# Attention scheduled in steps of one whole batch instead of eight heads

**Profiler page.** How to read it: one execution, slowest core, us unless ns; L and a number is a source line. 1 busy time by engine, 2 the same in 40 slices (tenths; PEclk the granted TensorE clock), 3 DMA queues, 4 the chain that set the end, 5 groups by cost and what they waited for, 6 DMA issues and landing times.

```text
span 617.1 us, 17985 instructions
## 1 busy us (share of the span) xinstructions
PE 575.5 (93%) x5099; PEld 501.0 (81%) x5100; DVE 451.7 (73%) x1400; ACT 433.8 (70%) x1630; POOL 288.4 (47%) x573
## 2 busy tenths in 40 slices
PE   2899999999999999999999999999768999999991
PEld 2788988988898898989889898988657887788870
DVE  2797787887878788787878878786853666666676
ACT  1588788887878778787877878787833656555550
POOL 4184436353352535335253533534334655557762
PEclk9999999999999999999999999999976999999996
DMA  7060000000000000000000020000021332254476
GB/s 223 21 172 18 2 19 20 22 23 19 26 18 17 17 21 15 24 26 17 17 17 17 17 60 9 17 0 18 7 64 46 88 84 73 73 142 99 118 282 188
DMA packets 41195, 33.29 MB, mean 54 GB/s; under 512 B 5304, under 2 KB 37184, under 8 KB 41152
## 3 DMA queue, kind: packets, MB, share of 16 engines
q1 hardware_dynamic: 30864, 17.43, 11.1%
q0 software_dynamic: 4608, 9.51, 4.6%
q10 hardware_dynamic: 5680, 5.84, 2.9%
HBM read 19.03 MB, written 13.73 MB: 53 GB/s over the span
## 4 chain that ended last, share of the span: by engine, by line
PE 89%; DVE 5%; DMA 2%; issue 2%; ACT 1%; POOL 1%; POOLq 0%; SPq 0%; DVEq 0%; ACTq 0%
PE m L1005 10%; PE sa L980 10%; PE pj L936 10%; PE pj L897 10%; PE m L992 9%; PE pj L898 7%; PE pj L899 7%; PE pj L1103 5%; PE sa L897 2%; PE sb L897 2%; PE m L1078 2%; PE sb L899 2%; PE sa L899 1%; PE sa L898 1%; PE sb L898 1%
## 5 line engine op out<-in xcount | busy, mean ns | idle before, releaser
L683 POOL DMA_INDIRECT results<-p_buf,places x80 | 77.8, 973 | 47.6 <-issue 27.1
L733 ACT ACTIVATE p_buf<-sa,neg_maxa 128x128 f32<-128x128 f32 x256 | 94.1, 392 | 0.0
L743 ACT COPY pT_buf<-m 128x512 f32<-128x512 f32 x128 | 69.2, 600 | 33.2 <-PE m L992 33.2
L733 ACT ACTIVATE p_buf<-sb,neg_maxb 128x128 f32<-128x128 f32 x256 | 91.7, 375 | 0.0
L539 POOL TENSOR_SCALAR ve<-mv 128x1 f32<-128x1 f32 (+1 forms) x48 | 20.2, 421 | 149.0 <-DVE mv L1277 138.6
L627 POOL DMA_INDIRECT sorted_rows<-rows,slot x64 | 66.2, 1035 | 31.7 <-issue 18.9
L980 PE MATMUL sa<-qkT 64*128 64x128 f32 x512 | 73.9, 285 | 0.0
L980 PE MATMUL sb<-qkT 64*128 64x128 f32 x512 | 73.9, 285 | 0.0
L1005 PE MATMUL m<-pT_buf,v 128*64 128x128 f32 x1024 | 70.9, 281 | 1.6 <-ACT pT_buf L743 1.6
L936 PE MATMUL pj<-woT,oT 128*128 128x128 f32 x512 | 67.4, 287 | 2.3 <-ACT oT L747 2.3
L980 PEld LDWEIGHTS sa<-qkT 64*128 64x128 f32 x512 | 61.7, 187 | 9.0 <-issue 2.9
(11 more groups left out here) (200 smaller groups left out, 1590.2 us busy)
## 6 DMA issues: line engine op xcount, KB each, us to landing
xt<-sorted_rows SPq DMA_DIRECT2D x64, 65.0 KB, 1.9
qkT<-results ACTq DMA_DIRECT2D x7, 512.0 KB, 5.5
x_in<-in_x SPq DMA_DIRECT2D x16, 128.0 KB, 2.2
c_in<-in_ctx SPq DMA_DIRECT2D x16, 128.0 KB, 2.3
out<-qkT ACTq DMA_DIRECT2D x8, 256.0 KB, 2.6
results<-p_buf,places POOLq DMA_INDIRECT x80, 2.3
sorted_rows<-pad_rows SPq DMA_DIRECT2D x2, 520.0 KB, 5.2
sorted_rows<-pad_rows SPq DMA_DIRECT2D x16, 65.0 KB
```

Source lines behind the costliest of these rows:

```text
L683: nc.gpsimd.indirect_dma_start(results, bass.IndirectOffsetOnAxis(places[:, r:r + 1], axis=0), y[:, r, :], None)\
L733: op = nc.scalar.activation(p_buf[:, c, m % PRING, i * P:(i + 1) * P], s_ps[m % 2][c][:, i * P:(i + 1) * P], ACT.Exp, bias=neg_max[c][:, m ...
L743: nc.scalar.copy(pT_buf[:, c, :], mixed(j, c)[:, :]).then_inc(probsT_ready[c], 1)
```

**Timings so far.**

| what | value |
|---|---|
| median of 3 runs | 620.61 us (620.24 to 621.08) |
| the profiled execution | 618.94 us, span 617.1 us |
| TensorE (PE) busy | 575.5 us, 93% |
| VectorE (DVE) busy | 451.7 us, 73% |
| ScalarE (ACT) busy | 433.8 us, 70% |
| GpSimd (POOL) busy | 288.4 us, 47% |
| the chain that ended last | PE 89%, DVE 5%, DMA 2%, issue 2% |

**Computes.**

```python
def attention(query, key, value, Wq, Wk, Wv, Wo, bo):       # 16 heads of 64
    qh = (query @ Wq.T).reshape(b, q, N_HEAD, D_HIDDEN) * scaling
    kh = (key @ Wk.T).reshape(b, k, N_HEAD, D_HIDDEN)
    vh = (value @ Wv.T).reshape(b, k, N_HEAD, D_HIDDEN)
    attn = softmax(einsum('bqhd,bkhd->bhqk', qh, kh))
    out = einsum('bhqk,bkhd->bqhd', attn, vh).reshape(b, q, N_HEAD * D_HIDDEN)
    return out @ Wo.T + bo

def ffn(x, router_w, w_gate, w_up, w_down):                  # 8 experts, top 2
    logits = xt @ router_w.T
    topk_vals, topk_idx = top_k(logits, 2)
    g = sigmoid(topk_vals);  g = g / (g.sum(-1, keepdims=True) + 1e-10)
    for e in range(8):
        ge = sum(where(topk_idx == e, g, 0), -1)
        out += ge[:, None] * ((silu(xt @ w_gate[e]) * (xt @ w_up[e])) @ w_down[e])

# x and ctx_1024: [32, 128, 128] float32; w_gate, w_up: [8, 128, 256]
x = x + tanh(g_xattn) * attention(layernorm(x), ctx_1024, ctx_1024, Wq, Wk, Wv, Wo, bo)
x = x + tanh(g_ffn) * ffn(layernorm(x), router_w, w_gate, w_up, w_down)
```

**Modification.** A step is now a whole batch of sixteen heads, and a body has four steps. TensorE turns the probabilities in four groups of four heads, each followed by one projection fill (slots A to D), then computes the sixteen heads of scores of the batch two ahead, the sixteen heads of values, two value projections with the turned row of the batch before between them, and the output projection. X2T and the logits leave the alternating fills: they use the two banks m0 and m1, which also hold the turned probabilities and the values, with semaphores of their own. The ring of probability buffers stays four octets, pT_buf doubles, and ScalarE holds back the last five exponentials of a batch (HELD = 11) to the next step. The choice of experts (`select`) and the count of a unit move into the same step as the RK fill that reads the count; GpSimd does `count_unit` ahead of `root_x2` in every second step. In the last body the plan of the expert tiles stands in the second and third of its four steps (before: the sixth to eighth of eight), and the last RK fill behind the last output projection.

```diff
@@ -27,14 +27,13 @@
 BU = 2
 BB = UB * BU
 OB = 2
-US = UB * OB
-STEPS = BU * US
+STEPS = BB
 NBODY = B // BB
 NOCT = B * OB
 NUNIT = B // UB
-AHEAD_SCORES = 3
-AHEAD_EXP = 2
-PRING = 4
+AHEAD = 2
+PRING = 2 * OB
+HELD = 11
 
 K = 2
...
@@ -69,33 +68,24 @@
 
 
 
-    us, q = divmod(j, US)
-    slots = {"A": [], "B": [], "C": []}
-    if q % 2 == 1 and not (first and j < OB):
-        slots["B"].append(("X2T", 0, j // OB - 1))
-    ahead = {
-        0: {"A": [("QK", 2), ("QK", 3)], "C": [("QK", 4), ("QK", 5)]},
-        1: {"A": [("QK", 6)], "C": [("QK", 7)]},
-        2: {"A": [("V", 0), ("XT", 0)], "B": [("V", 1)], "C": [("V", 2), ("V", 3)]},
-        3: {"A": [("QK", 0)], "C": [("QK", 1)]},
-    }[q]
-    for s, parts in ahead.items():
-        for name, part in parts:
-            unit = us + 2 if q == 3 or name == "XT" else us + 1
-            if not (last and unit >= BU):
-                slots[s].append((name, part, unit))
-    if q == 3 and not (first and us == 0):
-        slots["B"].append(("RK", 0, us - 1))
-    if first and j == 0:
-        slots["B"].append(("V", 2, 0))
-    if first and j == 1:
-        slots["B"].append(("V", 3, 0))
-    if last and j == US:
-        slots["A"].append(("CT", 0, 0))
-    if q % 2 == 1:
-        slots["C"].append(("WO", 0, j // OB))
-    if q % 2 == 1 and not (first and j < OB):
-        slots["C"].append(("LG", 0, j // OB - 1))
+    us, q = divmod(j, UB)
+    slots = {s: [] for s in "ABCDEFGH"}
+    unit = us + 1 + q
+    if not (last and unit >= BU):
+        for i, s in enumerate("ABCD"):
+            slots[s].append(("QK", i + 4 * (1 - q), unit))
+    if q == 0 and not last:
+        slots["E"].append(("XT", 0, us + 2))
+    if q == 1 and not (first and us == 0 or last and us == BU - 1):
+        slots["E"].append(("RK", 0, us - 1))
+    if last and j == 1:
+        slots["E"].append(("CT", 0, 0))
+    if not (last and us + 1 >= BU):
+        for i, s in enumerate("FG"):
+            slots[s].append(("V", i + 2 * q, us + 1))
+    slots["H"].append(("WO", 0, j))
+    if last and j == STEPS - 1:
+        slots["H"].append(("RK", 0, us - 1))
     return slots
 
...
             def body(bd):
                 for j in range(STEPS):
-                    us, q = divmod(j, US)
-                    if bd.first and j + 2 < E:
-                        split_expert(j + 2)
-                    if j % OB == 0 and not (bd.first and j == 0):
-                        root_x2(bd.batch(j // OB - 1))
+                    us, q = divmod(j, UB)
+                    if bd.first and j == 0:
+                        root_x(2)
+                    if bd.first:
+                        for e in range(2 * j + 2, min(2 * j + 4, E)):
+                            split_expert(e)
+                    if q == 1 and not (bd.first and us == 0):
+                        count_unit(bd.unit(us - 1), (us + 1) % BU)
+                    if not (bd.first and j == 0):
+                        root_x2(bd.batch(j - 1))
+                    if q == 1 and not (bd.last or bd.ending and us == 1):
+                        root_x(bd.unit(us + 3))
+                    if q == 0 and not bd.first:
+                        address_unit(bd.unit(us - 2), us, None if bd.second else 16 * K * (bd.it - 1))
+                    if not bd.first:
+                        scatter_batch(us, q)
                     if q == 1 and not bd.last:
-                        root_x(bd.unit(us + 2))
-                    if q == 0 and not bd.first:
-                        address_unit(bd.unit(us - 2), us, None if bd.second else 16 * UB * K * (bd.it - 1))
-                        scatter_batch(us, 0)
-                    if q == 1 and not bd.first:
-                        scatter_batch(us, 1)
-                    if q == 2 and not (bd.first and us == 0):
-                        count_unit(bd.unit(us - 1), (us + 1) % BU)
-                    if q == 3 and not bd.last:
                         residual(bd.unit(us + 2), us, 16 * bd.it + 32)
 
             for e in range(2):
                 split_expert(e)
             body(FIRST)
             body(SECOND)
-            with pool.Fori(2, NBODY - 1) as it:
+            with pool.Fori(2, NBODY - 2) as it:
                 body(Body(it))
+            body(ENDING)
             body(LAST)
...
-                elif name == "X2T":
-                    nc.scalar.copy(x2T[:, :], fill_ps[f.bank][:, 0:P]).then_inc(pj_moved[f.bank], 1)
-
-            def exps(n, m, heads, early=False):
+
+            def move_x2(b, bank):
+
+                act.wait_ge(x2_turned, b + 1)
+                nc.scalar.copy(x2T[:, :], bank[:, 0:P]).then_inc(x2T_ready, 1)
+
+            def exps(b, j, heads, early=False):
 
 
                 for h in heads:
-                    c, i = divmod(h, 4)
+                    o, c, i = h // 8, h // 4 % 2, h % 4
+                    n, place = OB * b + o, (OB * j + o) % PRING
                     if i == 0:
                         if not early:
                             act.wait_ge(transposed[c], n - (PRING - 1))
                         act.wait_ge(max_ready[c], n + 1)
-                    op = nc.scalar.activation(p_buf[:, c, m % PRING, i * P:(i + 1) * P], s_ps[m % 2][c][:, i * P:(i + 1) * P],
-                                              ACT.Exp, bias=neg_max[c][:, m % 2, i:i + 1], scale=1.0,
-                                              accum_out=sums[c][:, m % PRING, i:i + 1])
+                    op = nc.scalar.activation(p_buf[:, c, place, i * P:(i + 1) * P], s_ps[o][c][:, i * P:(i + 1) * P],
+                                              ACT.Exp, bias=neg_max[c][:, o, i:i + 1], scale=1.0,
+                                              accum_out=sums[c][:, place, i:i + 1])
                     if i == 3:
                         op.then_inc(exp_ready[c], 1)
 
-            def move_turned(n, j, c, early=False):
-                act.wait_ge(transposed[c], n + 1)
+            def move_turned(b, o, c, early=False):
+                act.wait_ge(transposed[c], OB * b + o + 1)
                 if not early:
-                    act.wait_ge(pv_done, n)
-                nc.scalar.copy(pT_buf[:, c, :], mixed(j, c)[:, :]).then_inc(probsT_ready[c], 1)
-
-            def move_values(n, j):
-                act.wait_ge(pv_done, n + 1)
-                nc.scalar.copy(oT[:, j % OB, :], mixed(j, 2)[:, :]).then_inc(oT_ready, 1)
+                    act.wait_ge(pv_done, OB * b)
+                nc.scalar.copy(pT_buf[:, o, c, :], m_ps[c][:, :]).then_inc(probsT_ready[c], 1)
+
+            def move_values(b, o):
+                act.wait_ge(pv_done, OB * b + o + 1)
+                nc.scalar.copy(oT[:, o, :], m_ps[o][:, :]).then_inc(oT_ready, 1)
 
             def gate_exps(u, us):
...
             def body(bd):
                 for j in range(STEPS):
-                    n = bd.octet(j)
-                    more = not (bd.last and j + AHEAD_EXP >= STEPS)
-                    early = bd.first and j + AHEAD_EXP < PRING
+                    n = bd.batch(j)
+                    us, q = divmod(j, UB)
 
                     def run(s):
                         for name, part, ref, f in bd.slot(j, s):
-                            move(name, part, f, ref, s)
-
-                    def exp_some(a, b):
-                        if more:
-                            exps(n + AHEAD_EXP, j + AHEAD_EXP, range(a, b), early)
-
-                    then = (5, 4, 6, 4)[j % US]
-                    exp_some(0, 1)
-                    for c in range(2):
-                        move_turned(n, j, c, early=bd.first and j == 0)
+                            move(name, part, f, ref)
+
+                    def exp_next(a, b):
+                        if not (bd.last and j + 1 >= STEPS):
+                            exps(n + 1, j + 1, range(HELD + a, HELD + b), bd.first and j == 0)
+
+                    def exp_new(a, b):
+                        if not (bd.last and j + AHEAD >= STEPS):
+                            exps(n + AHEAD, j + AHEAD, range(a, b))
+
+                    early = bd.first and j == 0
+                    move_turned(n, 0, 0, early)
                     run("A")
-                    exp_some(1, then)
+                    exp_next(0, 1)
+                    move_turned(n, 0, 1, early)
                     run("B")
-                    move_values(n, j)
+                    exp_next(1, 2)
+                    move_turned(n, 1, 0, early)
                     run("C")
-                    exp_some(then, 8)
-                    if j % US == 2 and not (bd.first and j < US):
-                        gate_exps(bd.unit(j // US - 1), (j // US + 1) % BU)
+                    exp_next(2, 3)
+                    move_turned(n, 1, 1, early)
+                    run("D")
+                    exp_next(3, 16 - HELD)
+                    run("E")
+                    exp_new(0, 3)
+                    move_values(n, 0)
+                    exp_new(3, 5)
+                    move_values(n, 1)
+                    run("F")
```

(241 more changed lines are left out.)

150 lines of the change are left out of this document (80 added, 70 removed).

**Estimate beforehand.** The prediction took TensorE, without idle time, to set the time in attention. From 620.6 us it added 8 for the chain and took off 5 at the end, 623.6; it predicted 623 us, between 611 and 637.

**After the run.** Run time went up by 1.1%.

The change took 626.06 us (624.84 to 627.45, 4 runs) against 620.42 us before: ratio 1.0111, interval [1.0083, 1.0138], 0.8 to 1.4% slower. The profiled execution has a span of 623.0 us, 5.9 us more than before. The mean granted clock differs a little from one execution of a kernel to the next, and these 5.9 us compare one at 0.976 before with one at 0.983 after; the change's two executions at 0.978 took 627.26 and 627.45 us.

What follows compares the result with a forecast made beforehand.

Steps and rivals of the forecast that it cites:

- The chain through count and root: Every second step: select, count, root and norm ahead of VectorE's maxima cost 14 units about 1 us each, taken as +8 us.
- Steady work within 0.2 us per batch, no idle time to remove: Steady attention: every matmul stays, TensorE has no idle time, so work per batch stays within 0.2 us.
- The opening: Stretch up to the first batch's sum; the prediction gave it no term of its own in its sum.
- The end, forecast at -5 us: After the last but one output projection: plan earlier, RK last, so the expert stage starts some 5 us earlier.
- the 7.8 us: Before the change, TensorE stands still 7.8 us behind VectorE's plan and the count, ahead of the last RK matmul.
- the later scatter: Last scatter of early rows moves to the last batch, behind count and root, limiting the end's gain to some 5 us.
- The other side: VectorE's lead hides the chain in all units, only the end counts: 614 us; chance of faster 0.40.

**Why the prediction was right, and where it was wrong.**

It forecast 623 us, slower, within 611 to 637; the time was 626.06 us against 620.42. The direction was right, and so was one of its two mechanisms, the longer chain on VectorE and GpSimd. That the sum came out near is luck: it put +8 us on steady attention, nothing on the opening and -5 on the end, and the profiles have +0.4, +8.4 and -2.9.

**The main cause.** In every second step (a step is a batch, two are a unit) the choice of experts, GpSimd's count and its inverse root now stand in one chain ahead of VectorE's normalized row, projection copy and maxima. VectorE waited 34.5 us for this root between 120 and 410 us, where its waits for a root made 8.8 us before. ScalarE's copies came late, and TensorE lost 1.4 us per unit at the ends of its value projections, which is as much as its own matmuls had come to save. With the choice and the count moved to the end of the step and the rank matmul to the next step, and nothing else, the kernel took 620.50 us, ratio 1.0012 to the kernel before instead of 1.0111: by the ratios, 6.1 of the 6.9 us of loss came back (the profiled spans differ by 4.0 us), and steady attention took 373.1 us, against 377.2 before the change and 377.6 with it. With the chain moved but the rank matmul behind the output projection nothing came back, 626.89 us, since TensorE then waited for a bank. So the chain eats what the change gives in steady attention, and the loss that is left over is the opening, with nothing to pay for it.

**The chain through count and root, priced at 1 us per unit and +8 us in all: right in mechanism, wrong in net.** The prediction had the row normalized some 8.5 us into the step and the values' copy at 11.7. The trace has the root's end at 5.9 and the copy at 9.2 us behind the sum that opens VectorE's step, since the root followed the count at once. TensorE also came sooner, so the waits were there, 12.1 us in 290 listed for TensorE, which had none before. The net loss of steady attention, however, was 0.4 us from the sum of batch 0 to that of batch 28, not 8.

**"Steady work within 0.2 us per batch, no idle time to remove": this step failed.** It took the time in which TensorE is busy for the price of the matmuls. The same matmuls took 0.7 us less per batch: per unit, scores 4.37 to 4.01 us and values 4.10 to 3.79, each now in one run per batch instead of two; the turned row 0.42 to 0.10, and turns 3.34 to 2.96, of which a part went to the projections behind them. The starts of the runs show it, the busy time does not. The Trainium skill, page Trainium Kernel Development and Optimization, section Best Practices, says to judge TensorE's distance to its limit by other measures than the matmuls' busy share, and the trace agrees: a stretch busy for 289.95 of 290 us before still had 1.4 us per unit of 27 to give.

**The opening was left out of the sum: this step failed.** The sum that adds the first batch's attention to its residual comes at 57.64 instead of 49.25 us, 8.4 us later. Of these, 3.2 us are work done ahead and spared at the end (two value projections at 0.81, turned inputs 0.53, eight heads of scores 1.0, from their times in a unit). 2.4 us are one wait of TensorE for the normalized input of unit 2, which the first step now needs; with that layer norm made ahead of the step the kernel took 622.26 us, ratio 1.0061, 3.1 us less by the ratios. Five shorter waits for VectorE and ScalarE make 2.3 us, against 1.1 before. The rest, 1.6 us, stays open.

**The end, forecast at -5 us: this step failed, though its sign held.** The prediction took the 7.8 us between the output projection of the last batch but one and the last rank matmul, 450.88 to 458.72 us before the change, for a stand of TensorE, because the chain that ended last runs over VectorE and GpSimd there. TensorE was busy for 3.8 of them, with turns and values. These are the windows of the kernel before, then those of the kernel after (us, then busy time of PE, PEld, DVE, ACT and POOL, granted clock, DMA share, GB/s):

```profile
450.88:458.72 7.84, 3.79 (x34) 2.73 (x35) 6.79 (x24) 3.04 (x7) 3.84 (x10) 0.91 0.10 27
450.97:466.20 15.23, 10.40 (x72) 8.94 (x70) 8.43 (x33) 5.11 (x10) 3.84 (x10) 0.71 0.21 48
```

```profile
460.63:469.75 9.12, 7.65 (x65) 6.64 (x65) 2.73 (x16) 3.21 (x7) 4.39 (x12) 0.81 0.03 8
```

The change did not remove waiting there. TensorE's waits from the sum of batch 28 to that of batch 31 make 8.0 us before and 8.1 after. Before the change they hold these two (426.4 to 466.2 us):

```profile
PE pj L940 <- DVE rows L1170: 2.9, 2, 2.3
...
PE pj L947 <- POOL counted L610: 0.8, 1, 0.8
```

After it a new wait of 2.8 us stands behind the plan on VectorE. TensorE's waits from 420 to 480 us, kernel after:

```profile
PE m L1009 <- DVE lg L1216: 4.0, 2, 2.8
PE m L1115 <- DMA xt<-sorted_rows: 3.3, 1, 3.3
```

Still the change takes 34.6 us between these two sums instead of 39.8. Of the 5.2 us, 3.2 are the work done ahead. The other 2.0 fit the granted clock, which the prediction did not ask for: over the last batch it is 0.71 before and 0.81 after, over the batch ahead of it 0.86 and 1.00. The last two output projections took 3.5 and 3.8 us before, and 2.0 us each after. The clock fell from 2.4 to 1.2 GHz at 457.3 us before the change, within the wait of 2.3 us behind the plan, and at 461.5 after it, 0.4 us behind the end of the wait of 2.8 us. No run here held the clock, so this part is read from the traces alone.

The second of the two waits after the change is the later scatter, as forecast: it puts the first expert tile 3.8 us behind the last sum instead of 1.5. With that scatter put first in its step the distance was 2.7 us; the time, 623.76 us, ratio 1.0098, is not clear of the change's. So the end gave 5.2 - 2.3 = 2.9 us, not 5.

**The sum.** Opening +8.4 (forecast 0), steady attention +0.4 (forecast +8), end -2.9 (forecast -5): +5.9 us of span. With the 3.2 us of work done ahead taken out of both ends, it is +5.2, +0.4 and +0.3. **The other side**, 614 us if the chain stayed hidden: with the chain and the rank matmul moved the time was 620.50 us, and it took the layer norm ahead of the first step and the early scatter too to reach 616.06 us, ratio 0.9936.

**What to carry to other kernels.**

When steps of a pipeline are merged, place the slow cross-engine chains anew: ask of each operation in an engine's list what the next engine is waiting for behind it, and put what nobody needs in this step at its end, with its matmul in the next. Price a reordering by the starts of the runs on the bounding engine, not by its busy share, and sum the opening and the end by themselves, since whatever is computed further ahead must first be computed before the first result. Where the chain that ended last runs over another engine, ask that stretch of the bounding engine itself before its length is counted as idle time, and look at the granted clock on both sides: here 7.8 us on the chain held 3.8 us of TensorE's work. When a fill moves, follow which bank each later one gets: with the rank matmul behind the output projection the kernel took 626.89 us, with it in the next step 620.50.

**What the runs showed of the hardware that was not expected.**

VectorE's products of two SBUF operands took longer beside GpSimd's work. In the timeline of the kernel after, 34 to 42 us, the first three of these run while GpSimd adds and casts (its L571 from 34.19 to 36.07, L620 from 36.02, L622 from 39.10 to 40.37), the fourth after it:

```profile
34.23 1.25 DVE L1396 TENSOR_TENSOR p_buf<-p_buf,rdena 128x512 f32<-128x512 f32 x1
35.41 1.21 DVE L1396 TENSOR_TENSOR p_buf<-p_buf,rdenb 128x512 f32<-128x512 f32 x1
...
39.13 1.78 DVE L1396 TENSOR_TENSOR p_buf<-p_buf,rdena 128x512 f32<-128x512 f32 x1
40.84 0.68 DVE L1396 TENSOR_TENSOR p_buf<-p_buf,rdenb 128x512 f32<-128x512 f32 x1
```

The same operation takes 0.68 us behind GpSimd's last one here, and 1.21 to 1.78 us beside GpSimd, while the copies and maxima from PSUM between them keep their 0.68. The Trainium skill, page SBUF — State Buffer, section SBUF: two separate sides, says that VectorE and GpSimd hold one shared pair of ports by turns, a whole instruction at a time, and that a VectorE operation with two SBUF inputs needs it against a GpSimd operation that reads SBUF; these durations agree. No run here took the GpSimd work away, so how much of the opening it costs is open.
